# Where the one-hot chunks, the product-made positions and the sums of rows stand among the twenty attention steps of a recommendation kernel

### What is the reference?

```python
mask = seq_inputs[:, :, 0] != 0                      # 2048 x 40
seq_embed  = concat([emb_seq[i][seq_inputs[:, :, i]] for i in range(2)], -1)   # 2048 x 40 x 128
item_embed = concat([emb_seq[i][item_inputs[:, i]] for i in range(2)], -1)
q = broadcast(item_embed)
info = concat([q, seq_embed, q - seq_embed, q * seq_embed], -1)
h = sigmoid(info @ att_W1 + att_b1)                  # 80
h = sigmoid(h @ att_W2 + att_b2)                     # 40
logits = where(mask, (h @ att_Wf + att_bf)[..., 0], NEG_INF)
user_info = einsum('bl,bld->bd', softmax(logits, -1), seq_embed)
info_all = bn_gamma * (concat([user_info, item_embed, other_info], -1) - bn_mean) * rsqrt(bn_var + BN_EPS) + bn_beta
info_all = prelu(info_all @ ffn_W1 + ffn_b1, ffn_a1)
info_all = prelu(info_all @ ffn_W2 + ffn_b2, ffn_a2)
return sigmoid(info_all @ out_W + out_b)
```

### Which lines change?

`STEPS` has positions 20 to 23, wholly product-made, as step 13, and 12 to 15 and 16 to 19 behind them as steps 14 and 15; 24 to 27 stay step 16. Steps 9 to 11 carry four chunks each, step 12 three and step 13 none, so `GROWN_STEP` is 13. Picking is at the start of step 13, with positions 20 to 23 first. Batch normalisation and the sums of quarters 1 and 2 of tile 0 are in step 12, and quarters 2 and 3 are weighed there; quarter 3 is summed in step 16. The row sums of positions 0 to 23 of tile 1 come in lots: 0 to 11 and, behind quarter 3, its join and the diagonal, 12 to 17 in step 16; 18 to 23 in step 17, ahead of the item's part of layer 1.

```diff
-        self.STEPS = [(0, 4 * g, 4) for g in range(10)] + [(1, 4 * g, 4) for g in range(7)] + [(1, 32, 4), (1, 36, 2), (1, 38, 2)]
+        self.STEPS = [(0, 4 * g, 4) for g in range(10)] + [(1, 4 * g, 4) for g in (0, 1, 2, 5, 3, 4, 6)] + [(1, 32, 4), (1, 36, 2), (1, 38, 2)]
...
     EARLY_CHUNKS, PER_STEP = 7, 3
+    CHUNKS_OF_STEP = [3] * 9 + [4, 4, 4, 3]
     MIXED_STEPS = {i: (s.MIXED.index((st[1], st[1] + st[2])) + 1) * NB for i, st in enumerate(STEPS) if (st[1], st[1] + st[2]) in s.MIXED and st[0] == 1}
     GATHERED = TILES * NX - UNITS * GROWN_SIZE
     PAUSE, IDLE_RUN = 384, 16
-    GROWN_STEP = -(-(CHUNKS - EARLY_CHUNKS) // PER_STEP)
+    GROWN_STEP = len(CHUNKS_OF_STEP)
 
     EARLY_TURN = GROWN_STEP
     EARLY_AWAKE = 8
     FIRST_1 = [i for i, st in enumerate(STEPS) if st[0] == 1][0]
 
-    PART_A, PART_B, LATE = (0, 24, GROWN_STEP + 2), (24, 36, COUNT - 2), (36, L)
+    PART_A, PART_B, LATE = (0, 24, GROWN_STEP + 3), (24, 36, COUNT - 2), (36, L)
     LATE_SIZE = LATE[1] - LATE[0]
 
     LOGITS_OF_PARTS = (PART_A[2] - 1, PART_B[2] - 1, COUNT - 1)
 
     SUM_STEPS, SUM_ROWS = 4, L // 4
-    FIRST_SUM = FIRST_1
-    SUM_OF_STEP = {FIRST_1 + 1: 0, FIRST_1 + 2: 1, FIRST_1 + 3: 2, GROWN_STEP + 1: 3}
+    QUARTERS_IN = {FIRST_1 + 1: (0,), FIRST_1 + 2: (1, 2), PART_A[2]: (3,)}
+    LAST_OF_0 = FIRST_1 + 2
+    FIRST_IN_MID = min(st[1] for st in STEPS[GROWN_STEP:] if st[0] == 1)
...
-    HALF_STEP = GROWN_STEP
+    HALF_STEP = max(MIXED_STEPS)
+    MIXED_TURN = {i: k + 1 for k, i in enumerate(sorted(MIXED_STEPS))}
...
     def grown_in(step):
 
-        first = EARLY_CHUNKS + PER_STEP * step
-        return [c for c in range(first, first + PER_STEP) if c < CHUNKS]
+        first = EARLY_CHUNKS + sum(CHUNKS_OF_STEP[0:step])
+        return list(range(first, first + sum(CHUNKS_OF_STEP[step:step + 1])))
...
-                    pe.wait_ge(picked_ready, 1)
+                    pe.wait_ge(picked_ready, 3)
...
                 if i in MIXED_STEPS:
 
-                    pe.wait_ge(picked_ready, i - GROWN_STEP + 1)
+                    pe.wait_ge(picked_ready, 1)
...
             def turn_mixed_rows(i):
 
-                pe.wait_ge(picked_ready, 2)
+                pe.wait_ge(picked_ready, 1)
                 if i == HALF_STEP:
+                    pe.wait_ge(mixed_rows_copied, 1)
                     for j in range(GROWN_SIZE):
                         last = nc.tensor.transpose(mixed_rows[:, j * E:(j + 1) * E], hist_t[E:D, j * P:(j + 1) * P], ident[E:D, E:D])
                 else:
-                    pe.wait_ge(mixed_rows_copied, 1)
                     for j in range(GROWN_SIZE):
                         last = nc.tensor.transpose(mixed_rows[:, j * D:(j + 1) * D], hist_t[:, j * P:(j + 1) * P], ident)
                 last.then_inc(mixed_rows_turned, 1)
...
-                if i > GROWN_STEP + 1:
+                if i > HALF_STEP:
...
-                if i == GROWN_STEP + 3:
+                if i == PART_A[2] + 1:
 
                     pe.wait_ge(part_ready, 1)
                     pe.wait_ge(diagonal_ready, 1)
                     nc.tensor.matmul(user_t[0], part_sum[:, 0, :], inv_diagonal[:, 0, :], start=True, stop=True).then_inc(user_done, 1)
-                if i == GROWN_STEP + 2:
+                if i == HALF_STEP + 1:
...
-            def weigh_in_place(rows):
+            def weigh_in_place(k):
 
                 act.wait_ge(weights_ready, 1)
-                for l in rows:
+                for l in range(k * SUM_ROWS, (k + 1) * SUM_ROWS):
...
                 tanh1(i)
+                if i == LAST_OF_0:
+                    weigh_in_place(2)
...
-                if FIRST_SUM <= i < FIRST_SUM + SUM_STEPS:
-                    weigh_in_place(range((i - FIRST_SUM) * SUM_ROWS, (i - FIRST_SUM + 1) * SUM_ROWS))
-                if i == GROWN_STEP + 3:
+                if i in (FIRST_1, FIRST_1 + 1):
+                    weigh_in_place(i - FIRST_1)
+                if i == LAST_OF_0:
+                    weigh_in_place(3)
+                if i == PART_A[2] + 1:
...
-                if i == 10:
+                if i == LAST_OF_0:
...
-                for n in reversed(range(0, UNITS, NB)):
+                for n in (NB, 0, 2 * NB):
...
+                if i == PART_A[2] + 1:
+                    add_rows(1, 1, 0, range(18, PART_A[1]))
                 if i == COUNT - 1:
                     add_rows(2, 1, PART_B[0], range(PART_B[0] + 4, PART_B[0] + 6))
                 add_item(i)
...
                 if i < GROWN_STEP:
                     for c in ahead[2:]:
                         heat(c)
-                    if i in SUM_OF_STEP:
-                        add_quarter(SUM_OF_STEP[i])
+                    if i == LAST_OF_0:
+                        batch_norm()
+
+                        nc.vector.tensor_scalar(fw2_low[:, :], fw2[0:H1, :], fa1, None, ALU.mult)
+                        nc.vector.tensor_scalar(ow_low[:, :], ow[0:H2, :], fa2, None, ALU.mult).then_inc(low_weights_ready, 1)
+                    for k in QUARTERS_IN.get(i, ()):
+                        add_quarter(k)
                     take_logits(i)
                 if i == GROWN_STEP:
                     dve.wait_ge(grown_copied, 1)
...
                     dve.wait_ge(grown_layer1_done, 1)
                     plus_item(grown_pre, 1, GROWN_SIZE).then_inc(grown_item_added, 1)
 
-                if i == 9:
-                    batch_norm()
-
-                    nc.vector.tensor_scalar(fw2_low[:, :], fw2[0:H1, :], fa1, None, ALU.mult)
-                    nc.vector.tensor_scalar(ow_low[:, :], ow[0:H2, :], fa2, None, ALU.mult).then_inc(low_weights_ready, 1)
                 if i == FIRST_1:
                     dve.wait_ge(weights_ready, 1)
                     nc.vector.reciprocal(inv_total[:, 0:1], total[:, 0:1]).then_inc(sum_step, 1)
                     sums_done[0] += 1
-                if i == GROWN_STEP:
+                if i == PART_A[2]:
+                    dve.wait_ge(weights_ready, 2)
+
+                    dve.wait_ge(mixed_rows_copied, len(MIXED_STEPS))
+                    add_rows(1, 1, 0, range(0, 12))
+                    for k in QUARTERS_IN[i]:
+                        add_quarter(k)
+                    join_quarters()
                     dve.wait_ge(sum_step, 1)
                     diagonal(0)
-                if i == GROWN_STEP + 1:
-                    add_quarter(SUM_OF_STEP[i])
-                    join_quarters()
-                if i == PART_A[2]:
-                    dve.wait_ge(weights_ready, 2)
-
-                    dve.wait_ge(mixed_rows_copied, len(MIXED_STEPS))
-                    add_rows(1, 1, 0, range(0, 20))
+                    add_rows(1, 1, 0, range(12, 18))
                 if i == PART_A[2] + 1:
-                    add_rows(1, 1, 0, range(20, PART_A[1]))
                     join_sums(1)
                 if i == PART_B[2]:
                     dve.wait_ge(weights_ready, 3)
```

More of the change, by code:

```diff
@@ L118, in build @@
     assert TILES == 2 and NB == 2 and CHUNKS % PER_PIECE == 0 and D == P and PAIR == P and GROWN_SIZE == 4
-    HALF_STEP = GROWN_STEP
+    HALF_STEP = max(MIXED_STEPS)
+    MIXED_TURN = {i: k + 1 for k, i in enumerate(sorted(MIXED_STEPS))}
     assert REL_ROWS * REL_COLS == CAST_COLS + 1 and STEPS[HALF_STEP][1] == s.MIXED[1][0]
-    assert sorted(MIXED_STEPS) == [GROWN_STEP, GROWN_STEP + 1] and STAGED == 2
-    assert STEPS[GROWN_STEP + 2][1] == PART_A[1] and STEPS[COUNT - 2][1] == PART_B[1]
+    assert sorted(MIXED_STEPS) == [GROWN_STEP, GROWN_STEP + 2] and STAGED == 2
+    assert EARLY_CHUNKS + sum(CHUNKS_OF_STEP) == CHUNKS and CHUNKS_OF_STEP[0] == PER_STEP
+    assert STEPS[PART_A[2]][1] == PART_A[1] and STEPS[COUNT - 2][1] == PART_B[1] and HALF_STEP == PART_A[2] - 1
     def grown_in(step):
-        first = EARLY_CHUNKS + PER_STEP * step
-        return [c for c in range(first, first + PER_STEP) if c < CHUNKS]
+        first = EARLY_CHUNKS + sum(CHUNKS_OF_STEP[0:step])
+        return list(range(first, first + sum(CHUNKS_OF_STEP[step:step + 1])))
     table_rows = table.rearrange("n v e -> (n v) e")
@@ L875, in _ @@
                 if i in MIXED_STEPS:
-                    act.wait_ge(mixed_rows_turned, i - GROWN_STEP + 1)
+                    act.wait_ge(mixed_rows_turned, MIXED_TURN[i])
                     rows = hist[:, 1, STEPS[i][1] * D:(STEPS[i][1] + GROWN_SIZE) * D]
@@ L1090, in maximum @@
                 else:
-                    new = max(first, STEPS[GROWN_STEP][1])
+                    new = max(first, FIRST_IN_MID)
                     dve.wait_ge(logits_done, done)
@@ L1220, in _ @@
                     sums_done[0] += 1
-                if i == GROWN_STEP:
-                    dve.wait_ge(sum_step, 1)
-                    diagonal(0)
-                if i == GROWN_STEP + 1:
-                    add_quarter(SUM_OF_STEP[i])
-                    join_quarters()
                 if i == PART_A[2]:
@@ L1230, in _ @@
                     dve.wait_ge(mixed_rows_copied, len(MIXED_STEPS))
```

(9 more changed lines are left out.)

### What does the profiler show before the change?

How to read it: one execution, slowest core, us unless ns; L and a number is a source line. 1 busy time by engine, 2 the same in 40 slices (tenths; PEclk the granted TensorE clock), 3 DMA queues, 4 the chain that set the end, 5 groups by cost and what they waited for, 6 DMA issues and landing times.

```text
span 247.7 us, 2981 instructions; the slowest of 8 cores (245.0 to 247.7 us)
## 1 busy us (share of the span) xinstructions
PE 216.7 (87%) x977; PEld 140.8 (57%) x977; DVE 190.6 (77%) x298; ACT 139.6 (56%) x247; POOL 208.0 (84%) x303
## 2 busy tenths in 40 slices
PE   0799997899998999999997979697969979876885
PEld 0756774567575676766664646464646624333462
DVE  4399999988959889898886788679981564676572
ACT  2477956655596566665664436969570623431543
POOL 3988888888888888888888888888888889888820
PEclk9999999999999999999999999999997999796899
DMA  6913442115111142115111111111111111111200
GB/s 158 277 24 66 130 136 55 23 24 168 23 21 21 24 109 82 21 24 169 21 23 21 21 25 23 21 21 21 24 21 21 21 21 24 21 21 21 21 11 3
DMA packets 7060, 12.28 MB, mean 50 GB/s; under 512 B 2566, under 2 KB 2706, under 8 KB 7046
## 3 DMA queue, kind: packets, MB, share of 16 engines
q0 software_dynamic: 4800, 4.92, 11.3%
q1 hardware_dynamic: 2246, 7.17, 9.5%
HBM read 12.09 MB, written 0.00 MB: 49 GB/s over the span
## 4 chain that ended last, share of the span: by engine, by line
POOL 64%; issue 13%; PE 13%; DVE 4%; ACT 3%; DMA 2%; DVEq 0%
POOL hist L437 43%; POOL idle L434 20%; PE pre L510 2%; POOL items L437 2%; PE grown L470 1%; DVE staged L1051 1%; PE pre L508 1%; DMA raw<-index 1%; DMA hist<-table,idx 1%; PE mid L470 1%; PE spare L470 1%; PE mid L515 1%; PE mid L525 1%; PE ffn L470 1%; DVE prod_t L1056 1%
## 5 line engine op out<-in xcount | busy, mean ns | idle before, releaser
L437 POOL DMA_INDIRECT hist<-table,idx x140 | 133.5, 954 | 23.0 <-issue 23.0
L977 DVE TENSOR_SCALAR hot<-rel_direct 128x1536 fp32r<-128x1536 bf16 x49 | 85.3, 1741 | 0.0
L434 POOL MEMSET idle<- 128x384 uint8 x149 | 64.9, 435 | 0.1
L818 ACT CAST hot<-hot 128x1025 fp32r<-128x1025 bf16 x49 | 51.5, 1050 | 17.6 <-DVE hot L973 13.2
L470 PE MATMUL grown<-hot,high_part 128*128 128x512 f32 x98 | 49.1, 501 | 0.1
L470 PE MATMUL grown<-hot,low_part 128*128 128x512 f32 x98 | 38.8, 396 | 0.0
L750 ACT ACTIVATE hidden<-pre,half_b 80x512 f32<-80x512 f32 (+1 forms) x20 | 13.2, 662 | 40.8 <-DVE pre L1062 28.8
L973 DVE TENSOR_SCALAR hot<-rel 128x1025 bf16<-128x1025 bf16 x49 | 33.2, 678 | 0.1
L1056 DVE TENSOR_TENSOR prod_t<-turned,item_t 128x512 f32<-128x512 f32 (+1 forms) x20 | 13.2, 661 | 22.0 <-ACT hist_t L747 16.4
L470 PEld LDWEIGHTS grown<-hot,high_part 128*128 128x128 f32 x98 | 18.5, 189 | 12.1 <-issue 10.0
L510 PE MATMUL pre<-prod_t,packed 128*80 128x512 f32 (+1 forms) x40 | 21.5, 622 | 3.9 <-DVE prod_t L1056 3.9
(11 more groups left out here) (212 smaller groups left out, 318.2 us busy)
## 6 DMA issues: line engine op xcount, KB each, us to landing
staged<-table SPq DMA_DIRECT2D x7, 896.0 KB
hist<-table,idx POOLq DMA_INDIRECT x140, 2.4
packed<-weights SPq DMA_DIRECT2D x1, 480.5 KB
raw<-index SPq DMA_DIRECT2D x1, 129.0 KB, 2.7
hist<-key_index SPq DMA_DIRECT2D x1, 110.0 KB
sparse_rows<-sparse_table,idx POOLq DMA_INDIRECT x6
items<-table,idx POOLq DMA_INDIRECT x4
y<-dense_t SPq DMA_DIRECT2D x2, 1.0 KB
```

The lines of the kernel that those rows point to most:

```text
L434: filler = nc.gpsimd.memset(idle[:, turn % (2 * IDLE_RUN), :], 0)
L437: gp.indirect_dma_start(rows, None, source, bass.IndirectOffsetOnAxis(ap=column, axis=0)).then_inc(landed, 16)
L818: nc.scalar.copy(hot[:, c % HOTS, 0:CAST_COLS + 1].rearrange("p (r x) -> p r x", r=REL_ROWS), hot16[:, c % HOTS16, :, 0:REL_COLS]).then_in ...
L977: nc.vector.tensor_scalar(hot[:, c % HOTS, DIRECT:].rearrange("p (u x) -> p u x", x=DIRECT_PITCH)[:, :, 0:GROWN_COLS], grown_columns(rel_d ...
```

### How long did it take before?

| What | Value |
| --- | --- |
| Time, median of 3 runs | 248.75 us |
| Profiled execution | 249.49 us, span of its slowest core 247.7 us |
| Spans of the eight cores | 245.0 to 247.7 us |
| TensorE busy | 216.7 us (87%) |
| VectorE busy | 190.6 us (77%) |
| ScalarE busy | 139.6 us (56%) |
| GpSimd busy | 208.0 us (84%) |
| Chain that ended last | GpSimd 64%, issue 13%, TensorE 13%, VectorE 4%, ScalarE 3%, DMA 2% |

### Faster or slower?

About level: a run takes 0.48% more time than it did.

The kernel after takes 249.92 us (median) against 249.23 us of the kernel before in the same runs: ratio 1.0048, 95% interval 1.0026 to 1.0070, so about 1.2 us slower. The forecast of 246.0 us, and its range, are missed.

What follows compares the result with a forecast made beforehand. The slowest core was taken as bound by the backlog of steps 13 to 16: step 19 starting on landing gives minus 3.7 us, part given back for the clock, so 248.75 - 2.7 is 246.0 us, range 244.2 to 248.2.

Steps and rivals of the forecast that it cites:

- cutting the row sums in three keeps step 17 on time: VectorE in step 16: 18 chained row sums hold it 4.7 us; cut in lots, they no longer delay step 17's product.
- Gathers keep their rate, so the last rows land where they do now.: History gathers: count and 1.55 us each stay; step 19's rows, gathered at 226.5, land at 229.0 us.
- The fourth chunk makes steps 9 to 11 late by 1 to 3 us, and picking starts near 185 us.: Steps 9 to 12: a fourth chunk adds 2.4 us of VectorE and ten matmuls; picking, now 197.6, starts near 185 us.
- Picking 12 us earlier lets steps 13 to 15 finish before step 16's rows land, near 204 us.: Steps 13 to 15, slowest core: picking 12 us earlier lets them finish before step 16's rows land near 204 us.
- Step 19 starts as its rows land, which gives 3.7 us on the slowest core, and the tail behind it may shrink towards 15 us on the others.: Step 19: turned at 229.0, not 232.7 us, on the slowest core, its 15.0 us tail staying; core 3's 16.7 may shrink.
- The forecast's own sum: Slowest core ends near 244.5 us, called about 2.7 under 247.7; 248.75 - 2.7 gives 246.0 us.
- The clock.: TensorE's waits between steps 16 and 19 lower its clock over the tail; some 5 us of work doubles, for 250 us.

### Why was the prediction wrong?

**The main cause of the slower time.** The change moved three pieces of VectorE's work, the sum of quarter 3 of tile 0, the join of the four quarter sums and the diagonal that scales by the softmax total (2.3 + 1.0 + 0.3 us, here the lump), out of steps 14 and 15 into step 16, where they stand ahead of the product of step 17. With these three out of step 16 again, in steps 14 and 15, and the rest of the change kept, the kernel took 248.74 us, 0.9989 of the kernel before (0.9959 to 1.0019), where the change as made took 1.0048 (1.0026 to 1.0070). With these three alone moved into step 16 of the kernel before, it took 251.13 us, 1.0112 (1.0054 to 1.0171).

**The step that failed: "cutting the row sums in three keeps step 17 on time".** The forecast read the 4.7 us of row sums that held VectorE in step 16 and credited the cut. But 18 of the 20 rows stay ahead of the product of step 17, so the cut frees about 0.5 us, and the 3.6 us of the lump that come between them were left out of the sum at nothing. On core 4 the work ahead of that product grew from 5.2 us (217.67 to 222.83) to 8.4 us (216.75 to 225.14). The kernel before with the cut alone took 0.9993 (0.9965 to 1.0022). This turned the sign, but it is the smaller share of the miss: without the lump the change is still only 0.1% faster, about 0.3 us of the 2.7 that were forecast. The rest is the missing gain of the next steps.

**Gathers keep their rate, so the last rows land where they do now.** Right: with the lump out of step 16 core 0 turned step 19 at 228.27 us, waiting for the landing; the estimate was 229.0.

**The fourth chunk makes steps 9 to 11 late by 1 to 3 us, and picking starts near 185 us.** Mis-sized. Step 12 started at 177.9 on core 4, 4.7 us behind the 173.2 of the kernel before, and picking at 189.9. The estimate looked at VectorE's and TensorE's chunks only. In step 11 ScalarE weighs ten rows (3.0 us) ahead of the copy that TensorE needs, and in step 12 VectorE sums quarters 1 and 2 (4.7 us) right up to the start of picking. With 24 matmuls of three chunks left out step 12 was about 2 us earlier on the three cores that kept their clock and picking at most 0.6 us, so the fourth chunk's matmuls alone were not it.

**Picking 12 us earlier lets steps 13 to 15 finish before step 16's rows land, near 204 us.** Wrong. Picking came 6.4 us earlier on core 4, but three steps run behind it in place of two: 22.1 us from picking to the start of step 16 in place of 13.6. Step 16 started at 212.0 us, 2.1 later than before. The forecast left 19 us for the three steps, from 185 to 204; it started 4.9 us too early and was 3.1 us short, 8.0 us together. The kernel before with only the row sums cut, and picking at 195.4 to 197.6 us, took 0.9993 (0.9965 to 1.0022), the same as the kernel without the lump that picks at 189.6 to 191.8 us.

**Step 19 starts as its rows land, which gives 3.7 us on the slowest core, and the tail behind it may shrink towards 15 us on the others.** The tail did not shrink on a core that was on time with step 19: core 0 without the lump took 16.7 us from there to its end, as core 3 of the kernel before had. The end of such a core does not hang on step 19. GpSimd gathers the sparse rows for the last network behind the history rows; in the kernel before with the row sums cut the last of these gathers was issued at 235.5 us on core 0, landed at 239.1, and the core ended at 245.4. The last chains of six of its eight cores run over these gathers, and seven cores ended at 245.2 to 245.7 us. The change touches nothing of that queue, and its end is read here as the floor of all these kernels. An execution of the kernel before in which all eight cores ended at 245.5 or 245.6 us took 247.43 us; the forecast of 246.0 lay below the floor. From the 247.7 of the slowest core at most 2.2 us could be won, and on average less, since that core takes 246.9 to 247.2. The forecast's own sum is off as well: 244.5 is 3.2 us under 247.7, and 2.7 under it is 245.0.

**The clock.** It was named as a risk for the tail and came into play before it, in step 17, where TensorE waits for VectorE. Without the lump core 4 was granted 0.50 at 226 to 232 us, step 18 took 5.7 us there for 3.0 at full clock, and the core ended at 246.6 us. The Trainium skill, "TensorE: Matmul & The Clock Gate", section "Part 1: The HAM clock gate", says that a monitor of how busy TensorE has been sets its clock, full rate or half; core 4 agrees: TensorE was busy 3.6 us of the 6 ahead of the stretch at 0.50. But a wait does not always bring the fall: core 0 of the same execution waited as long (2.44 us against 2.46) and kept 1.00 up to 232 us. So a wait bought for VectorE's sums can be paid a second time in the step behind it, and on which core is not settled here.

**A rival that fell.** TensorE's queue stood 4.8 to 5.3 us at the user matmul, which scales the sum of tile 0's rows, in step 17. With that matmul moved to step 18 the product of step 17 still came at 225.6 us on core 4 (225.1 as the change was made).

What stays open: what picking at 185 us would be worth, since no run reached it; how much of step 12's lateness belongs to ScalarE's weighing, which was not moved; and how far the time would fall with the sparse rows gathered sooner. The floor is read from the chains, and no run moved those gathers.

### What carries over to other kernels?

When work is cut into lots around a critical operation, add up everything that stands ahead of that operation afterwards, not only the piece that was cut: here 5.2 us of row sums became 8.4 us of rows, quarter, join and diagonal. The sum of a quarter, 2.3 us, cost nothing measurable in step 14, where VectorE waited 2.4 us, and with its join and diagonal it cost over 2 us in step 16, so place reductions by the measured waits of their engine. And before a milestone is moved earlier, count the steps that will then stand behind it without cover, and look at what cores that are already on time end with, and at the chain that ended last there: that is the floor, and here it lay in GpSimd's queue, which the change did not touch.

### What did the runs show of the hardware that was not expected?

- Less work on TensorE went with a lower clock, by way of a longer wait. With 24 matmuls left out of three chunks TensorE waited 3.15 to 3.71 us for a copy of ScalarE's in place of about 1.85, and the matmuls right behind that wait took 2.0 us in place of 1.1 on five of the eight cores; core 7 was granted 0.82 over 160 to 179.1 us, where the kernel after has 1.00. On cores 0, 3 and 5 waits of 3.22 to 3.40 us left the clock at 1.00. The kernel took 250.7 and 252.7 us, against 249.9.
- Being late at the last step can cost nothing. Core 3 turned step 19 at 228.72 us before and at 230.46 after, and ended at 245.4 and 245.3. Early, TensorE waited 0.49 us for the sparse rows and was granted 0.66 at 234 to 238 us; late, it did not wait for them and kept 1.00.
- VectorE's sum of ten rows per partition, 1280 elements read with a stride, took 2.28 to 2.48 us, 1.8 ns an element, and an elementwise product of 512 took 0.68 us, 1.3 ns an element. The Trainium skill, "VectorE: DVE Perf Modes", section "Rules for kernel authors", calls `tensor_reduce`, with which this sum is made, the slowest operation of the engine and advises to consider restructuring it on a hot path; the trace agrees as far as these two go, and the sum was the largest part of the lump.
